# The second attention's maxima are turned one piece of rows later, and the listing's arrays come under two semaphores

## What was changed

In `LATER`, piece 4 (512 columns, its maximum taken by VectorE) moves ahead of `TURN` into the same group, and the group behind it keeps pieces 5 and 6 in place of 4, 5 and 6. The four arrays that the ranking needs are loaded first and under the old semaphore, now counted to 4 loads; `nth`, `order` and `empty` come after them under a new semaphore, which VectorE waits for before the first group of marks and ScalarE before its first use of `nth`.

```diff
 LATER = ((12, 13), (14, 15), (16, 17), (18, 19), (20, 21), (22, 23),
-         (0, 1), (2, 3), (TURN,), (4, 5, 6), (7, 8, 9), (10, 11))
+         (0, 1), (2, 3), (4, TURN), (5, 6), (7, 8, 9), (10, 11))
...
-            for sb, name in ((later, "later"), (again, "again"), (steps, "steps"), (count, "count"), (nth, "nth"),
-                             (order, "order"), (empty, "empty")):
+            for sb, name in ((again, "again"), (later, "later"), (steps, "steps"), (count, "count")):
                 sp.dma_start(sb[:], a[name]).then_inc(tables, 16)
+            for sb, name in ((nth, "nth"), (order, "order"), (empty, "empty")):
+                sp.dma_start(sb[:], a[name]).then_inc(lists, 16)
...
         def _(pe):
-            pe.wait_ge(tables, 16 * 7)
+            pe.wait_ge(tables, 16 * 4)
...
             nc.scalar.activation(ex[:], lm[:], ACT.Exp).then_inc(ex_ready, 1)
+            act.wait_ge(lists, 16 * 3)
...
             link(nc.vector.tensor_scalar(by_tile(self_[:]), rep[:], 0.0, None, ALU.is_lt))
-            dve.wait_ge(tables, 16 * 7)
+            dve.wait_ge(tables, 16 * 4)
...
                 if g == 0:
-                    dve.wait_ge(tables, 16 * 7)
+                    dve.wait_ge(lists, 16 * 3)
```

More of the change, by code:

```diff
@@ L1017, in experts @@
         at, pos, cnt = ht[:, 0], dn[:, 0], dn[:, 1]
-        listing = ("tables", "chain", "ex_ready", "ones_set", "ranked", "marked",
+        listing = ("tables", "lists", "chain", "ex_ready", "ones_set", "ranked", "marked",
                  "tall_ready", "nth_ready", "listed", "indexed", "which_ready")
-        (tables, chain, ex_ready, ones_set, ranked, marked, tall_ready, nth_ready,
+        (tables, lists, chain, ex_ready, ones_set, ranked, marked, tall_ready, nth_ready,
          listed, indexed, which_ready) = (c.sem(n) for n in listing)
```

## What the kernel has to compute

```python
x = x + _layernorm(_L0_attn_ref(_layernorm(x), ...))
x = x + _layernorm(_L0_ffn_ref(_layernorm(x), ...))
x = x + _layernorm(_L1_attn_ref(_layernorm(x), ...))
x = x + _layernorm(_L1_ffn_ref(_layernorm(x), ...))

# _L1_attn_ref, B, S = 2, 1024 here, D = 256, H = 32, HD = 8
f = jax.nn.log_sigmoid((x @ Wf.T + bf).astype(jnp.float32))
c = jnp.cumsum(f, axis=1)
scores = jnp.einsum('bihd,bjhd->bhij', q, k) * scale
scores = scores + (c[:, :, None, :] - c[:, None, :, :]).transpose(0, 3, 1, 2)
scores = jnp.where(causal[None, None], scores, -jnp.inf)
p = jax.nn.softmax(scores, axis=-1)
o = jnp.einsum('bhij,bjhd->bihd', p, v).reshape(b, s, D)
```

## Where the time went without the edit

| what | value |
|---|---|
| time, median of 3 runs | 1442.72 us |
| the profiled execution's own time | 1441.66 us |
| its span | 1439.5 us |
| VectorE busy, whole span | 1127.7 us (78%) |
| TensorE busy, whole span | 1103.2 us (77%) |
| window 868 to 1228 us, inside the second attention: VectorE busy | 321.40 of 360.00 us |
| the same window: TensorE busy | 325.12 us |
| the same window: ScalarE busy | 244.27 us |
| the same window: granted TensorE clock | 1.00 |

### Its profile

The page is one execution under the profiler, slowest core; times in us unless marked ns, Lnnn a source line. Parts: engine busy times, 40 slices in busy tenths (PEclk is TensorE's granted clock), DMA queues, the critical chain, the costliest instruction groups (busy, mean ns, idle before and its releaser), DMA issues. The chain is left out here.

```text
span 1439.5 us, 26684 instructions
## 1 busy us (share of the span) xinstructions
PE 1103.2 (77%) x7861; PEld 515.5 (36%) x7861; DVE 1127.7 (78%) x3622; ACT 897.5 (62%) x1703; POOL 463.1 (32%) x683
## 2 busy tenths in 40 slices
PE   5466766666516999990687899899989888678995
PEld 2122222222313666660462333232333323343664
DVE  7999999999877444445857999999999997476664
ACT  4899999999722443332572666666666677265452
POOL 1333333333104777772120222222222222123331
PEclk9555555555556999995796999999999999798998
DMA  4477786776454222227244111111111110400001
GB/s 129 108 140 144 147 156 135 147 143 122 91 175 123 74 78 78 78 81 232 72 151 153 45 58 55 65 55 60 54 59 57 55 62 29 110 1 1 1 15 44
DMA packets 222661, 128.94 MB, mean 90 GB/s; under 512 B 164680, under 2 KB 202696, under 8 KB 222136
## 3 DMA queue, kind: packets, MB, share of 16 engines
q1 hardware_dynamic: 201096, 100.96, 28.3%
q0 software_dynamic: 6896, 16.04, 3.4%
q10 hardware_dynamic: 14528, 10.24, 2.8%
HBM read 55.60 MB, written 37.62 MB: 65 GB/s over the span
## 5 line engine op out<-in xcount | busy, mean ns | idle before, releaser
L1809 ACT ACTIVATE qkv_made<-qkv_lower 128x1024 f32<-128x1024 f32 (+3 forms) x256 | 208.0, 871 | 105.7 <-PE qkv_lower L1625 105.7
L454 PE MATMUL a_sc<-l_k,l_q 16*128 16x512 bf16 (+3 forms) x384 | 164.1, 499 | 115.9 <-DVE a_mx L645 113.2
L1589 PE MATMUL qkv_upper<-l_k,all_y 64*128 64x512 bf16 (+3 forms) x768 | 211.8, 338 | 44.6 <-DVE qkv_mx L2003 25.2
L1999 DVE CUSTOM_DVE_ANT_0 all_y<-qkv_upper,all_mask 128x384 bf16<-128x384 f32 (+3 forms) x512 | 231.5, 485 | 9.2 <-PE qkv_upper L1589 3.0
L1855 POOL TENSOR_SCALAR_AFFINE_SELECT qkv_made<-qkv_made 128x256 f32<-128x256 f32 x256 | 103.0, 408 | 364.1 <-ACT qkv_made L1809 274.4
L645 DVE CUSTOM_DVE_ANT_0 a_rows<-a_sc,all_mask 128x1024 bf16<-128x1024 f32 (+7 forms) x256 | 191.5, 748 | 1.2 <-PE a_sc L454 1.2
L1625 PE MATMUL qkv_lower<-all_y,l_k 64*128 64x384 bf16 (+3 forms) x768 | 173.4, 330 | 6.7 <-DVE all_y L2020 0.9
L2003 DVE TENSOR_REDUCE qkv_mx<-qkv_upper 128x1 f32<-128x512 f32 x256 | 172.9, 686 | 6.9 <-PE qkv_upper L1589 6.6
L1644 PE MATMUL qkv_upper<-qkv_made,qkv_v_heads 128*32 128x384 f32 (+3 forms) x1920 | 177.5, 433 | 0.0
L518 ACT ACTIVATE a_unread<-a_rows 128x1024 bf16<-128x1024 bf16 (+7 forms) x256 | 170.6, 667 | 0.0
L509 ACT ACTIVATE a_rows<-a_rows 128x1792 bf16<-128x1792 bf16 (+6 forms) x112 | 117.0, 1045 | 15.3 <-DVE a_rows L655 15.3
(11 more groups left out here) (260 smaller groups left out, 1975.2 us busy)
## 6 DMA issues: line engine op xcount, KB each, us to landing
qkv_made<-out_rows SPq DMA_DIRECT2D x16, 512.0 KB, 8.1
o_rows<-qkv_made SPq DMA_DIRECT2D x32, 256.0 KB, 2.0
l_k<-k_rows SPq DMA_DIRECT2D x60, 128.0 KB
all_y<-q_rows SPq DMA_DIRECT2D x128, 48.0 KB
a_raw<-in_gate ACTq DMA_DIRECT2D x16, 224.0 KB, 2.9
a_raw<-in_up ACTq DMA_DIRECT2D x16, 224.0 KB, 3.5
ride_wd<-in_down SPq DMA_DIRECT2D x1, 3584.0 KB, 16.8
k_rows<-qkv_parts SPq DMA_DIRECT2D x8, 384.0 KB, 3.3
```

The lines of the kernel that those rows point to most:

```text
L454: last = nc.tensor.matmul(sc[:, n % 3, lo // 512, 0:w], q_sb[32 * h:32 * h + hd, u % 2, qb * P:(qb + 1) * P], k_sb[32 * h:32 * h + hd, u % ...
L1589: nc.tensor.matmul(row[:, n % SLOTS, 0:w], q_sb[of_head, u % RING, POS[qb] * P:(POS[qb] + 1) * P], k_sb[of_head, u % RING, lo:lo + w], sta ...
L1809: nc.scalar.activation(probs[:, n % GR, lo:hi], st[:, n % 2, lo:hi], ACT.Exp).then_inc(exp_done, 1)
L1999: nc.vector.tensor_tensor_reduce(out=passed[:, n % SLOTS, 0:w], in0=tile[:, 0:w], in1=mask[:, at:at + w], scale=1.0, scalar=-3e38, op0=ALU ...
```

## Forecast, written ahead of the run

The prediction took VectorE to set the second attention's pace, TensorE close behind. From 1442.7 us it took 9.6 us for the attention and 2.3 us for the listing, giving 1430.8 us; it predicted 1431 us, between 1426 and 1439 us.

## On the chip

Faster: a run takes 0.85% less time than it did.

The change took the kernel from 1442.97 to 1430.03 us (medians of four runs each), a ratio of 0.9915 with a 95% interval of 0.9902 to 0.9928: 12.3 us less, between 10.4 and 14.1 us. The profiled execution took 1430.47 us with a span of 1428.6 us, against 1441.66 and 1439.5 us before.

What follows compares the result with a forecast made beforehand.

Steps and rivals of the forecast that it cites:

- VectorE sets the pace, with TensorE close behind: Second attention: VectorE runs its maxima almost without a gap; its one large gap, before adding turned maxima, is 0.65 us per unit.
- VectorE waits 0.3 to 0.4 us for the piece that now comes first: Second attention, each unit: TensorE writes the 512-column piece from 1007.42 us at latest, in 0.39 us; the wait was 0.62 us.
- The transposes run behind the piece's maximum, so the wait for them nearly vanishes: Second attention, each unit: the piece's maximum occupies VectorE about 0.6 us, hiding the eight transposes of 0.62 us.
- A gain of 0.2 to 0.4 us in each unit, 0.3 us taken, 9.6 us in all: Second attention: shorter VectorE waits save 0.3 us in each of 32 units, with ScalarE following and no engine given added work.
- The upper end: Second attention: 0.4 us gained per unit if the values after the turn also start earlier and piece 7 moves with them.
- The listing gains 2.3 us and keeps them: Listing, before the scan: VectorE's 2.40 us wait for the last of seven loads nearly goes, all on the gathers' chain.
- The other side, TensorE as the true limit and both waits paid: Second attention: piece late, transposes not hidden, 0.39 us added in each of 32 units; 1453 us; chance of slower 0.05.
- The milder form: Second attention: a later wait in the unit takes the attention's gain back, leaving 1440 us; chance of within 0.2% 0.11.

## Afterwards

### Why the prediction was right

The main cause of the 12.3 us is that VectorE, which sets the pace in the second attention, no longer stands still while TensorE transposes the maxima. The wait was 0.62 us in a unit, 19.9 us over 31 units; with piece 4 (one of the 24 pieces of scores) ahead of the turn, which is the transposes, it is gone in all but one unit, and with the new list alone the kernel was 9.5 us faster (6.4 to 12.6 us). With the same dealing of pieces but the turn left ahead of piece 4, the wait of 0.62 us stayed and the time too (ratio 0.9996, 0.9984 to 1.0008). So a piece that VectorE works on during the transposes is needed. It is not enough: with piece 4 ahead of the turn but three pieces in the group behind it, in place of two, the kernel took 1444.38 us, no better than before (ratio 1.0010, 1.0000 to 1.0021).

Two lines of the kernel before that the points below use, the transposed scores ahead of the turn and the products with the values:

```profile
1007.21 0.28 PE L1625 MATMUL qkv_lower<-all_y,l_k 64*128 64x256 bf16 x1
...
1009.04 1.06 PE L1644 MATMUL qkv_upper<-qkv_made,qkv_v_heads 128*32 128x256 f32 x16
```

Point by point:

- *VectorE sets the pace, with TensorE close behind.* It held. With less idle time on VectorE and no work taken away, the unit went from 14.04 to 13.68 us. How close TensorE is, one run showed: with three pieces kept in the group behind the turn, the products with the values started 0.58 us later than in the change, VectorE waited 0.39 us behind them, and the kernel took 1444.38 us, no better than before.
- *VectorE waits 0.3 to 0.4 us for the piece that now comes first.* This term was mis-sized: it is 0.17 us. The estimate put the piece where the transposes had stood, at 1007.42 us, 0.21 us behind the transposed scores that start at 1007.21 us. But after the change the piece starts 0.01 us behind them (1001.37 and 1001.38 us). The likely reason, read from the shapes and not tried apart, is that each of these two matmuls uses 64 rows of the array, one head's rows each, while the transposes use all 128. The next scores, of the piece's own head and so on its own 64 rows, start 0.22 us behind it (1001.60 us). With the same dealing but the turn left ahead of piece 4, the 0.21 us stood there again (1005.80 and 1006.01 us). The Trainium skill (TensorEngine Tiling (Array Packing), Key Properties) says that different tiles can load weights and multiply in parallel; the starts 0.01 us apart agree.
- *The transposes run behind the piece's maximum, so the wait for them nearly vanishes.* It held: after the change the piece's maximum and the transposes both start at 1001.80 us, the transposes take 0.62 us, and VectorE starts the addition 0.66 us after the maximum, where back to back it would be 0.61 us. The 0.05 us are what is left of the wait.
- *A gain of 0.2 to 0.4 us in each unit, 0.3 us taken, 9.6 us in all.* It was 0.36 us, inside the bounds: the wait of 0.62 us became one of 0.17 us, 0.45 us less, and from there to piece 7, behind the addition, some 0.08 us of it go again (2.46 against 2.38 us). Between the first and the last addition, 31 periods, the gain came to 11.4 us in the traces (437.5 and 426.1 us), so the 9.6 us were 1.8 us too little, for the most part by the mis-sized wait. The upper end needed the products with the values to start earlier, and they do: 2.50 us behind the start of the two long maxima against 2.86 us before (1009.04 - 1006.18). Piece 7, behind the values, moved by the same 0.36 us.
- *The listing gains 2.3 us and keeps them.* The wait of 2.40 us for the last of seven loads went in full, and with the loads alone changed the kernel was 2.6 us faster (0.7 to 4.5 us). That agrees with a gain that lasts, but the interval does not exclude that a part is lost on the way, and the trace of the whole change shows none of it any more at the first addition (780.7 against 780.6 us). Kernels with the same old loads differ there by 3.5 us, so this step stays open.
- *The other side, TensorE as the true limit and both waits paid.* It did not happen in the change. The milder form, in which a later wait takes the gain back, is what happened with three pieces kept behind the turn: 15.1 us of waits for the transposes went (16.8 to 1.7 us), and 19.3 us of other waits came (9.5 us, and 5.5 us grown to 15.3 us).

The sum was 1431 us with 9.6 and 2.3 us taken off; measured were 1430.03 us, and the two parts run apart (the new list alone, the two semaphores alone) add to 12.1 us against 12.3 us together. That the sum lies within 1 us is in part luck: the attention's term was too small, and how much of the 2.3 us reaches the end is known only to within 0.7 to 4.5 us.

### What to carry to other kernels

When one engine's list of work also orders another's, and the engine that sets the pace stops for a hand-over (here eight transposes of 0.62 us), put one independent piece whose input comes early in front of the hand-over; then follow the ring of buffers and the in-order work behind it, since one piece too many there gave the whole gain back. Let a consumer wait only for the loads it reads: 2.4 us were spent waiting for arrays that the scan does not read, one of them of 1280 KB and first read 8.8 us after the scan starts (424.4 and 415.65 us).

### What the runs showed of the hardware

Which matmul stood next in TensorE's order changed when it started. A piece of 64 rows and a score matmul of the other 64 rows started 0.01 us apart, where a transpose of 128 rows started 0.21 us behind the same score matmul; reading the old start as the new one's made the estimated wait 0.2 us too long in each unit. That the rows they use are the reason is argued from the shapes.

Behind the experts' loop of gathers and scatters, four kernels that are the same program up to there start the next block's first VectorE instruction at 659.2, 660.3, 660.7 and 661.3 us. A difference of 1 us there between two single traces says nothing. At the start of the attention's first addition, where their lists of pieces differ already, they are 3.5 us apart (779.2 to 782.7 us).
